# Neighbour counts packed three to a column inside another product, and the stage behind the third layer cut into eight groups

**Profiler page.** The page is one execution under the profiler, slowest core; times in us unless marked ns, Lnnn a source line. Parts: engine busy times, 40 slices in busy tenths (PEclk is TensorE's granted clock), DMA queues, the critical chain, the costliest instruction groups (busy, mean ns, idle before and its releaser), DMA issues. The chain is left out here.

```text
span 11005.3 us, 304562 instructions
## 1 busy us (share of the span) xinstructions
PE 9486.8 (86%) x112903; PEld 7077.0 (64%) x112904; DVE 9644.3 (88%) x10951; ACT 5151.6 (47%) x4385; POOL 3.6 (0%) x7
## 2 busy tenths in 40 slices
PE   2999999998099999999999999929999838888883
PEld 1999999998044444444444444429999828888883
DVE  5988888888688888888988888879999779999996
ACT  3666666653011111111111111129999828888883
POOL 0000000000000000000000000000000000000000
PEclk6999999999599999999999999969999959999996
DMA  9999999974311111111111111133333337777774
GB/s 322 279 276 274 275 272 273 276 202 119 125 34 32 33 33 33 33 33 33 33 33 33 34 34 32 32 128 102 100 101 100 99 109 152 153 153 152 152 153 115
DMA packets 1947290, 1364.61 MB, mean 124 GB/s; under 512 B 1671090, under 2 KB 1804722, under 8 KB 1911732
## 3 DMA queue, kind: packets, MB, share of 16 engines
q1 hardware_dynamic: 1919924, 1332.95, 47.3%
q10 hardware_dynamic: 26752, 23.54, 0.7%
HBM read 748.00 MB, written 204.47 MB: 87 GB/s over the span
## 5 line engine op out<-in xcount | busy, mean ns | idle before, releaser
L821 PE MATMUL p_rowv<-p_hot,p_parts 128*128 x16920 | 3811.8, 380 | 133.7 <-issue 72.4
L821 PEld LDWEIGHTS p_rowv<-p_hot,p_parts 128*128 128x128 bf16 x16920 | 1601.5, 98 | 2280.7 <-issue 499.3
L896 DVE TENSOR_TENSOR p_best<-p_rowv,p_best x2050 | 2507.0, 1223 | 312.2 <-PE p_rowv L821 266.5
L873 ACT ACTIVATE p_order<-p_count,p_turn 128x512 bf16<-128x512 f32 x1032 | 681.1, 686 | 3584.4 <-PE p_count L812 3584.2
L536 PE MATMUL p_s_acc<-p_s_rhs,p_s_m 128*128 128x66 bf16 x49152 | 2155.7, 193 | 2.7 <-issue 2.5
L500 DVE SCALAR_TENSOR_TENSOR p_s_m<-p_s_negs,p_s_d,p_s_mask 128x1024 bf16<-128x1024 f32 x1536 | 1881.9, 1280 | 220.7 <-PE p_s_acc L536 213.6
L1275 PE MATMUL p_acc<-p_vals,p_wT 128*128 128x128 f32 x16384 | 2040.9, 279 | 0.5 <-ACT p_wT L1224 0.5
L1275 PEld LDWEIGHTS p_acc<-p_vals,p_wT 128*128 128x128 f32 x16384 | 1952.5, 195 | 1.5 <-ACT p_wT L1224 0.8
L536 PEld LDWEIGHTS p_s_acc<-p_s_rhs,p_s_m 128*128 128x128 bf16 x49152 | 1884.2, 97 | 3.2 <-issue 3.2
L887 DVE TENSOR_SCALAR p_hot<-p_order,p_turn 128x1024 bf16 x2820 | 1312.2, 480 | 220.4 <-issue 192.3
L531 PE MATMUL p_s_acc<-p_s_rhs,p_s_mask 128*128 128x132 bf16 x12288 | 1409.5, 222 | 0.0
(11 more groups left out here) (209 smaller groups left out, 4045.7 us busy)
## 6 DMA issues: line engine op xcount, KB each, us to landing
p_neg<-negn SPq DMA_DIRECT2D x512, 512.0 KB, 4.0
p_s_raw<-in_adj SPq DMA_DIRECT2D x220, 1024.0 KB, 5.2
negn<-p_s_neg SPq DMA_DIRECT2D x220, 512.0 KB, 4.1
p_s_rhs<-rhs SPq DMA_DIRECT2D x512, 214.0 KB, 3.2
p_o_raw<-in_adj SPq DMA_DIRECT2D x36, 1024.0 KB, 9.8
negn<-p_o_neg SPq DMA_DIRECT2D x36, 512.0 KB, 7.4
p_s_negs<-rows SPq DMA_DIRECT2D x8, 2048.0 KB, 11.2
rhs<-p_o_r SPq DMA_DIRECT2D x4, 3168.0 KB, 11.5
```

What stands on the lines that cost most here:

```text
L821: last = nc.tensor.matmul(rowv[:, bass.ds(s % ROWS, 1), h].rearrange("p a c -> p (a c)"), parts[:, part, pair * 2 + side], hot[:, side, ba ...
L896: nc.vector.tensor_tensor(cols_, rowv[:, bass.ds((s + ROWS - LAG) % ROWS, 1)].rearrange("p a h c -> p (a h c)"), cols_, ALU.max).then_inc( ...
```

**Timings so far.**

| | us |
|---|---|
| time, median of 3 runs (range) | 11012.48 (11010.44 to 11016.58) |
| profiled execution, its own time / its span | 11007.09 / 11005.3 |
| tensor engine busy, L536 / L531 / L527 (overlapping) | 2155.7 / 1409.5 / 789.8 |
| vector engine, L500 (three a step), mean of one | 1.280 |
| vector engine, L505 (one a step), mean of one, from 300 to 2700 | 0.683 |
| vector engine idle ahead of L500, released by L536 | 213.6 |
| scalar engine idle ahead of L559, for a DMA, from 300 to 2700 | 66.5 |
| tensor engine busy from 300 to 1500 / from 1500 to 2700 | 1179.39 / 1182.53 of 1200 each |
| vector engine L483, L484, L487 (`tallied`), mean of one | 0.425, 1.033, 0.599 |
| vector engine, one pass of `finish2` over all 64 tiles (L1358 and eleven like it) | 8.69 |
| vector engine idle ahead of L1357, for the loads of `finish2` | 29.6 |
| vector engine copy of one 128x128 tile out of PSUM, L163 | 0.292 |
| scalar engine copy of one 128x128 tile out of PSUM, L157 | 0.267 |
| a table load of the scalar engine (L549) | 1.283 |
| an accumulator read of the vector engine (L1152) | 0.082 |
| tensor engine, 128x128 f32: transpose L144 / product L149, mean of one | 0.356 / 0.386 |

**Computes.**

```python
# layer 0: attention with 4 heads of 32
h = (x @ W.T).reshape(n, H, HEAD_DIM)
e = leaky_relu(sum(h * attn_src)[:, None, :] + sum(h * attn_dst)[None, :, :], 0.2)
alpha = softmax(where((adj == 0)[:, :, None], -inf, e), axis=1)
x = layernorm(x + einsum('ijh,jhd->ihd', alpha, h).reshape(n, -1))
# layer 1: maximum over the neighbours
x = layernorm(x + max over j with adj[i, j] != 0 of x[j])
# layer 2: attention with one head, softmax over the neighbours
x = layernorm(x + softmax(leaky_relu(s_i + s_j.T, 0.2) + where(adj > 0, 0, -1e9)) @ x)
# layer 3: attention on h = x @ W, with a threshold
h = x @ W
e = leaky_relu((h @ a_src)[:, None] + (h @ a_dst)[None, :], 0.2)
valid = (adj > 0) & (h.sum(axis=1) != 0)[None, :]
att = where(valid, softmax(where(valid, e, NEG), axis=1), 0)
... # weak entries dropped, times the number of valid neighbours
x = layernorm(x + elu(h + attention @ h))
```

**Patch.** In `operands0`, `which` shrinks from 64 columns to 22 (`NCN`): three source tiles share a column, as the digits 1, 256 and 65536 of one number. These 22 columns are now the tail of the third 132-column product with `mask`, so 15 products remain for each target tile. For that the two kinds of right-hand side lie in another order: the 132 columns that `mask` needs are now one run, and the 66 columns of a head are now two runs of 33 for `m1`. `tallied` takes the digits apart again with six more vector instructions. `finish2` is rewritten: 8 groups of 8 tiles go through load, add, normalise, transpose, product and store as a pipeline over the engines; row sums are accumulated inside the instructions that make the values; and the scores come out of the product itself, as three more columns `W3 @ [a_src, a_dst, 1]` of its weights.

```diff
     U0W = 3 * HEADS * HW
-    R0W = 6 * HEADS * HW + T
+    NCN = -(-T // 3)
...
-        f = sb("o_f", [P, QT, HEADS, 2, HW], F32)
+        f = sb("o_f", [P, QT, 2, HEADS, HW], F32)
         g = sb("o_g", [P, QT, HEADS * 2 * HW], F32)
         r3 = sb("o_r3", [P, QT, 3, HEADS * 2 * HW], BF16)
-        which = sb("o_which", [P, T, T], BF16)
+        which = sb("o_which", [P, T, NCN], BF16)
...
-            nc.vector.memset(which[:].rearrange("p a b -> p (a b)")[:, ::T + 1], 1.0).then_inc(which_ok, 1)
+            for n in range(3):
+                nc.vector.memset(which[:].rearrange("p a b -> p (a b)")[:, n * NCN::3 * NCN + 1],
+                                 256.0 ** n).then_inc(which_ok, 1)
...
-        RW = 3 * W2
+        TALLIES = 9
+        ROUND1, ROUND2 = 1.5 * 2.0 ** 31, 1.5 * 2.0 ** 39
...
+                packed, done = st[:, :, U0W:], ch * TALLIES
+                digit = near[:].rearrange("p t (c e) -> p e t c", e=3)
+                nc.vector.tensor_scalar(split[:, 0], packed, -16448.0, ROUND2, ALU.add, ALU.add).then_inc(tally, 1)
+                dve.wait_ge(tally, done + 1)
+                nc.vector.tensor_scalar(digit[:, 2], split[:, 0], ROUND2, 2.0 ** -16, ALU.subtract,
+                                        ALU.mult).then_inc(tally, 1)
+                dve.wait_ge(tally, done + 2)
+                nc.vector.scalar_tensor_tensor(split[:, 1], digit[:, 2], -65536.0, packed, ALU.mult,
+                                               ALU.add).then_inc(tally, 1)
+                dve.wait_ge(tally, done + 3)
+                nc.vector.tensor_scalar(split[:, 0], split[:, 1], -64.0, ROUND1, ALU.add, ALU.add).then_inc(tally, 1)
+                dve.wait_ge(tally, done + 4)
+                nc.vector.tensor_scalar(digit[:, 1], split[:, 0], ROUND1, 2.0 ** -8, ALU.subtract,
+                                        ALU.mult).then_inc(tally, 1)
+                dve.wait_ge(tally, done + 5)
+                nc.vector.scalar_tensor_tensor(digit[:, 0], digit[:, 1], -256.0, split[:, 1], ALU.mult,
+                                               ALU.add).then_inc(tally, 1)
+                dve.wait_ge(tally, done + 6)
+                pairs = near[:, :, :T].rearrange("p t (n k) -> p t n k", k=2)
                 nc.vector.tensor_tensor(here[:], pairs[:, :, :, 0], pairs[:, :, :, 1], ALU.add).then_inc(tally, 1)
...
-                            nc.tensor.matmul(acc[:, t, U0W:U0W + T], mask[:, k, tile], rhs[:, k, RW:], start=False,
-                                             stop=False, skip_group_check=True)
                             for part in range(3):
-                                both = rhs[:, k, part * W2:(part + 1) * W2].rearrange("p (h u c) -> p h u c", h=HEADS, u=2)
-                                nc.tensor.matmul(acc[:, t, W2:U0W].rearrange("p (h c) -> p h c", c=HW), mask[:, k, tile],
-                                                 both[:, :, 1], start=False, stop=False, skip_group_check=True)
+                                wide = W2 // 2 + (NCN if part == 2 else 0)
+                                lo = part * W2 + W2 // 2
+                                nc.tensor.matmul(acc[:, t, W2:W2 + wide], mask[:, k, tile], rhs[:, k, lo:lo + wide],
+                                                 start=False, stop=False, skip_group_check=True)
                             for hd in range(HEADS):
                                 for part in range(3):
-                                    lo = part * W2 + hd * 2 * HW
-                                    last = nc.tensor.matmul(acc[:, t, hd * 2 * HW:(hd + 1) * 2 * HW], m1[:, k % 2, hd, tile],
-                                                            rhs[:, k, lo:lo + 2 * HW], start=False, stop=False,
-                                                            skip_group_check=True)
+                                    sides = rhs[:, k, part * W2:(part + 1) * W2].rearrange("p (u h c) -> p u h c", u=2,
+                                                                                           h=HEADS)
+                                    last = nc.tensor.matmul(
+                                        acc[:, t, hd * 2 * HW:(hd + 1) * 2 * HW].rearrange("p (u c) -> p u c", u=2),
+                                        m1[:, k % 2, hd, tile], sides[:, :, hd], start=False, stop=False,
+                                        skip_group_check=True)
                         last.then_inc(m1_used, 1)
...
     def finish2(sb, ps, sem, block):
-        ident = ident_of["h"] = sb("h_ident", [P, P], F32)
-        X, tmp, stat = sb("h_X", [P, T, P], F32), sb("h_tmp", [P, T, P], F32), sb("h_stat", [P, 3, T], F32)
...
+            for g in range(NGR):
+                sp.dma_start(U[:, group(g)], sums[group(g), :, :P + 1].rearrange("t p c -> p t c")).then_inc(in_g[g], 16)
+                sp.dma_start(X[:, group(g)], x_2[:, group(g)]).then_inc(in_g[g], 16)
+            for g in range(NGR):
+                sp.wait_ge(x_ok, g + 1)
+                sp.dma_start(x_3[:, group(g)], X[:, group(g)]).then_inc(x_st, 16)
+                sp.wait_ge(h_ok, g + 1)
+                sp.dma_start(h_3[:, group(g)], h[:, group(g)]).then_inc(x_st, 16)
...
+            def add(g):
+                dve.wait_ge(in_g[g], 32)
+                link(nc.vector.reciprocal(inv[:, group(g)], U[:, group(g), P]))
+                for t in range(g * G, g * G + G):
+                    last = nc.vector.scalar_tensor_tensor(X[:, t], U[:, t, :P], inv[:, t:t + 1], X[:, t], ALU.mult, ALU.add,
+                                                          accum_out=stat[:, 0, t:t + 1])
+                link(last)
+                nc.vector.tensor_scalar(stat[:, 1, group(g)], stat[:, 0, group(g)], -1.0 / P, None,
+                                        ALU.mult).then_inc(mean_ok, 1)
+            def norm(g):
+                dve.wait_ge(ssq_ok, g + 1)
+                nc.vector.tensor_scalar(stat[:, 3, group(g)], stat[:, 2, group(g)], 1.0 / P, EPS, ALU.mult,
+                                        ALU.add).then_inc(var_ok, 1)
+                dve.wait_ge(std_ok, g + 1)
+                link(nc.vector.reciprocal(inv[:, group(g)], stat[:, 4, group(g)]))
+                for t in range(g * G, g * G + G):
+                    last = nc.vector.tensor_scalar(X[:, t], X[:, t], stat[:, 1, t:t + 1], inv[:, t:t + 1], ALU.add,
+                                                   ALU.mult)
+                last.then_inc(x_ok, 1)
+            def keep(g):
+                dve.wait_ge(h_mm, g + 1)
+                nc.vector.tensor_copy(h[:, group(g)], pH[:, :, :P])
+                nc.vector.tensor_copy(sc[:, 0:3, group(g)], pH[:, :, P:P + 3].rearrange("p t k -> p k t")).then_inc(h_ok, 1)
...
+            for g in range(1, NGR + 2):
+                if g < NGR:
+                    add(g)
+                if g <= NGR:
+                    norm(g - 1)
+                if g >= 2:
+                    keep(g - 2)
+            dve.wait_ge(h_ok, NGR)
...
+            for g in range(NGR + 1):
+                if g < NGR:
+                    act.wait_ge(mean_ok, g + 1)
+                    for t in range(g * G, g * G + G):
+                        last = nc.scalar.activation(junk[:, t % G], X[:, t], ACT.Square, bias=stat[:, 1, t:t + 1],
+                                                    accum_out=stat[:, 2, t:t + 1])
+                    last.then_inc(ssq_ok, 1)
+                    act.wait_ge(var_ok, g + 1)
+                    nc.scalar.activation(stat[:, 4, group(g)], stat[:, 3, group(g)], ACT.Sqrt).then_inc(std_ok, 1)
+                if g:
+                    act.wait_ge(turned, g)
+                    if g > 2:
+                        act.wait_ge(h_mm, g - 2)
+                    nc.scalar.copy(xT[:, (g - 1) % 2], pT[:]).then_inc(xT_ok, 1)
+            ra(act)
...
+            nc.tensor.transpose(pW[:, :P], W[:, :P], ident[:]).then_inc(wt_tr, 1)
+            pe.wait_ge(wt_ok, 1)
+            nc.tensor.matmul(pW[:, P:P + 3], WT[:], at[:], start=True, stop=True).then_inc(wa_mm, 1)
+            pe.wait_ge(w_ok, 1)
+            for g in range(NGR):
+                pe.wait_ge(x_ok, g + 1)
+                if g:
+                    pe.wait_ge(xT_ok, g)
+                for b in range(G):
+                    last = nc.tensor.transpose(pT[:, b], X[:, g * G + b], ident[:])
+                last.then_inc(turned, 1)
+                pe.wait_ge(xT_ok, g + 1)
+                if g:
+                    pe.wait_ge(h_ok, g)
+                for b in range(G):
+                    last = nc.tensor.matmul(pH[:, b, :P + 3], xT[:, g % 2, b], W[:], start=True, stop=True)
+                last.then_inc(h_mm, 1)
+            pe.wait_ge(sc_ok, 1)
```

More of the change, by code:

```diff
@@ L60, in build @@
     U0W = 3 * HEADS * HW
-    R0W = 6 * HEADS * HW + T
+    NCN = -(-T // 3)
+    R0W = 6 * HEADS * HW + NCN
     scratch = {}
@@ L233, in store_rhs @@
                 sp.wait_ge(r_ok, n + 1)
```

(98 more changed lines are left out.)

**Effect.** The edit saved 1.2% of the run time.

The changed kernel takes 10883.01 us (10877.45 to 10886.46), against 11012.93 us for the kernel before in the same runs: a ratio of 0.9884, 95% interval 0.987 to 0.9898, some 130 us faster. The profiled execution spans 10880.4 us, 124.9 less than before.

| piece, from one marker to the next | before, us | after, us | difference |
|---|---|---|---|
| start to the first instruction of the summing phase's setup (`p_s_steep` on the vector engine) | 235.4 | 251.1 | +15.7 |
| summing phase of layer 0, to the store of `full_d` | 2488.2 | 2466.5 | -21.7 |
| the phases between, to the first load of `finish2` | 6050.0 | 6042.5 | -7.5 |
| `finish2`, to the next phase's load of `p_dall` | 196.5 | 84.6 | -111.9 |
| the rest | 2035.2 | 2035.8 | +0.6 |

The account below looks back on a forecast made before the run. The prediction took the tensor engine to set the pace in layer 0 and `finish2` to run nearly all in series. 11012 - 70 + 5 - 95 gave about 10852 us; it predicted 10850 us, range 10795 to 10915.

Parts of the forecast that it names:

- 65 us gained in layer 0: Layer 0: 70 us saved by packing the counts, less about 5 us for the tally's extra instructions.
- 95 in the stage behind layer 2: `finish2`, 196 us nearly all in series before, becomes a pipeline of about 100 us: 95 us saved.
- 100 us were estimated for the whole stage: `finish2` as a pipeline over groups, with first load and tail: about 100 us.
- not 8 to 9: `finish2`: one group was estimated at 8 to 9 us, with vector and scalar work shared between the engines.
- two a group were counted: `finish2`, scalar engine: two table loads of 1.28 us in each group, beside eight squares.
- 20 ns a tile x 8 x 512 steps are 82 us: Layer 0, tensor engine: counting product removed (30 ns), 22 columns added elsewhere (10 ns), so 82 us; 70 us were counted.
- the vector engine's 4.35 us with the tensor engine's 4.4: Layer 0, per step: vector engine needs about 3.67 + 0.68 = 4.35 us, close to the new pace of 4.4.
- The rival by which the `m1` products suffer from reading two runs of 33 columns: Layer 0: 5 ns on each of 49152 products loses 246 us, time about 11090 us; chance of slower 0.04.
- The six extra vector instructions that take the packed counts apart: Layer 0, tally: some 2 us a chunk, mostly where the vector engine waits at a chunk's start; about 5 us.
- The load on the DMA engines, named as a possible brake: Layer 0: a DMA share of 0.98 may hold part of the gain back; 70 us counted of 82.

**Why the prediction was right about the time and wrong about where it comes from.**

The prediction said 10850 us (10795 to 10915), from 65 us gained in layer 0 and 95 in the stage behind layer 2. Measured were 10883 us: 113 us from that stage, and 16 us from all the rest, which is what a kernel with the packed counts alone gained. The direction and the range held, because two errors partly cancelled: the packing gave 49 us less than expected, the stage 18 us more.

**The main cause of the gain: the stage behind layer 2 stopped running in series.** It took 196.5 us and now takes 84.6; with everything else changed but this stage left as it was, the kernel took 10996.1 us, so the stage is worth 113 us of the 130. The mechanism was as forecast: five of the twelve passes of 8.69 us vanish into three more product columns, and the others overlap with loads, product and stores. From the first load to the vector engine's first reciprocal of the sums 27 us passed before and pass 7 now; from there to the store of the scores it was 157 and is 74; the tail to the next phase's load was 13 and is 4. How the middle part divides between the passes that vanish and those that overlap, no run separates. The size was off by 15 us: 100 us were estimated for the whole stage. A group costs 7.7 us and not 8 to 9. One reason may be the table loads, though no run tested it: one load of 1.283 us stands in the stage, where two a group were counted. Eight of the 64 squares ran before that load and the others after it, between the square roots and copies. The Trainium skill's page "ScalarE: Activation LUTs", section "Table sets: the hidden batching unit", says that functions are loaded as named sets, with cheap ones in every set. With that rule the trace agrees: 64 squares, 8 square roots and 8 copies needed one load.

**What failed: the step "20 ns a tile x 8 x 512 steps are 82 us", on the ground that the tensor engine sets the pace.** It failed twice. The path was wrong: the masks have two buffers. Each has to be made (4.27 us on the vector engine), used (4.56 us on the tensor engine before, about 4.4 now) and handed over twice (near 0.5) before it can be written again, and two steps share that round. So a step was about 4.65 us before and 4.60 after, more than either engine's own time in both kernels, and what the tensor engine wins counts about half. The summing phase fell by only 21.7 us, and by 14.2 in the kernel with the packed counts alone, whose code for this phase is the same. The prediction compared the vector engine's 4.35 us with the tensor engine's 4.4, as though the slower of the two set the pace, and took the tensor engine's 98% busy share and the vector engine's waits for it as proof. The proof that it was the round: with four buffers in place of two and nothing else but one wait that they need, the changed kernel took 10808.2 us, 75 less, with steps of 4.43 us, the tensor engine's own time; the kernel before with the same four buffers took 10967.9, 44 less. With four buffers the packing shortens the phase by 56.8 us, with two by 21.7.

The size was wrong too: 56.8 us is less than 82. The median tile fell from 569 to 555 ns, by 14 and not 20, and 14 ns x 8 x 512 are 57 us. The products with `mask` gained 26 ns, more than forecast, and the twelve `m1` products lost 11.

**What was not foreseen: the smaller table is slower to write.** Rows of 1628 bytes in place of 1712 made each of four big stores take 15.4 us in place of 11.5, with the same bytes, and the counting columns, now 352 KB in pieces of 44 bytes, took 27.3 us where 1024 KB in pieces of 128 had taken 22.1. Some of these stores hold up the vector engine, whose buffer they free (its wait for them grew from 13.3 to 23.6 us), and the adjacency behind them in the queue (the scalar engine's wait for it grew from 150.5 to 168.2 us). The first phase grew by 15.7 us, which cancelled most of what the summing phase gained; with the old row length and pieces of 128 bytes the kernel took 10864.4 us, 19 less, and the phase was as long as before. Why a row of 1628 bytes is slower was not separated. In the records of the DMA packets the typical piece of 1584 bytes took 69 ns with either row length; four fifths of the extra packet time sit in the slowest tenth of the pieces, of which the slowest hundredth took over 133 ns before and over 585 after. The Trainium skill's page "Collectives: The Full Stack", section "Rules for kernel authors", asks for 32-byte alignment of buffers, to prevent a read-modify-write in hardware; that page is about collectives, and this program has none. One row start in eight falls on such an address with 1628 bytes and one in two with 1712, if the table itself starts on one. The slower stores would fit that, the unchanged typical piece would not obviously, and no run here varied the alignment alone.

**What held, and what came true in small.** The rival by which the `m1` products suffer from reading two runs of 33 columns was priced at 5 ns a product and 246 us (on top of 10852 that is 11098 us, not 11090). The twelve of a tile went from 361 to 372 ns, so 0.9 ns each, some 45 us of the tensor engine's time. Whether the two runs are the reason stays open: with the longer rows, where the products read two runs as well, the twelve took 368 ns. The six extra vector instructions that take the packed counts apart, 1.89 us a chunk by their means, were given 5 us and cost nothing that shows: from a chunk's last `m1` product to the next chunk's first product the tensor engine paused 6.8 us before and 6.5 after, which fits the eight copies out of PSUM in between (0.580 us each before, 0.545 after). The load on the DMA engines, named as a possible brake, was not what held the steps: with four buffers more of them went through in the same window, 453 in 2100 us against 440, at 275 GB/s against 271.

**Left open.** The phases between layer 0 and the rewritten stage are 7.5 us shorter, though none of their code changed. The profiled executions of all six kernels place this. From the store of the counts to the first fill of layer 1's maximum it took 262.2 and 262.4 us in the two kernels without packed counts and 259.4 to 259.8 in the four with them. From there to the store of that maximum it took 4162.0 to 4163.7 us in the three kernels with the old stage behind layer 2 and 4156.7 to 4158.3 in the three with the new one, although that stage runs later. Why, no run shows.

**What to carry to other kernels.**

When two engines pass work through two buffers, a step takes half a buffer's full round (make, use and both hand-overs) where that is longer than the slower engine's time, as it was here (4.60 against 4.43 us); if both are near each other, a gain on either counts only about half. Here four buffers ended that; three were not tried. A busy share of 98% of a pipelined engine does not show that it sets the pace: look whether each of the two engines waits for the other. And before a table in DRAM is made smaller, look at the length of its pieces and rows: here fewer bytes took longer to write.

**What was not expected of the hardware.**

- The same 3168 KB in the same pieces of 1584 bytes took 15.4 us to land with rows 1628 bytes apart and 11.6 with rows 1712 apart.
- A store of 352 KB in pieces of 44 bytes took 27.3 us, one of 1024 KB in pieces of 128 bytes 21.8: the pieces were 8192 in both, and the store with a third of the bytes took longer.
